# A conditioned state-space layer with experts: other order of the first loads, one table load in the prologue, batch 1's conditioning behind dt, and the last output projection spread over slots 13 to 15

### Which function is being tuned?

```python
def cond(x, ids, W, b, A, B):                  # 8 batches, an adapter of rank 16 for each
    return x @ W.T + b + 2.0 * (x @ A[ids].T) @ B[ids]

def attn(h, ...):                              # H = 1024, D = 2048, N = 16 states
    u, gate = split(h @ W_in.T)                # 2048 channels each
    u = silu(causal_conv(u, taps=4) + conv_b)
    dt, Bm, Cm = split(u @ Wx.T, [64, 16, 16]) # each one with its own rmsnorm
    delta = softplus(dt @ Wdt.T + dt_bias)
    state[t] = exp(delta[t] * A) * state[t-1] + (delta[t] * u[t]) * Bm[t]
    y[t] = sum_over_states(state[t] * Cm[t]) + u[t] * D
    return (y * silu(gate)) @ W_out.T

x = x + attn(cond(x, ids1, ...))
h = x @ base_W.T + base_b + adapter2(x, ids2)  # rank 16
w = top_2_of_8(softmax(h @ gate_w.T)), normalised to sum 1
x = x + sum_e w[e] * (h @ lora_A[e].T) @ lora_B[e].T     # 8 experts of rank 64
```

### Which lines change?

In the prologue the input of batch 0 is loaded first, then the adapter's first factor, then the first weight tile, then the adapter's rows; the adapter matmul waits for two loads only, and the first conditioning chunk waits for the rows and the evacuated adapter product just before its last matmul. ScalarE loads the table with Ln and Exp once ahead of the norm. The first two conditioning chunks of batch 1 stand behind the dt matmuls on TensorE, the gate of slot 0 stands ahead of the third, and the other five are in slot 0; ScalarE evacuates them behind the decays. The first B rows are loaded ahead of the second softplus.

In slots 124 to 127 (12 to 15 of the last batch) a part has 4, 5, 6 and 7 channel blocks (4 each before), from full tiles of 512 KB, two to a slot; the tail has 4, 3, 2 and 1 blocks left for the four pairs (4 each before). In slot 127 y of slot 126 is summed and gated right behind the last scan, and both last additions of planes are left to TensorE: eight identity matmuls in place of two, without GpSimd's last add and fold. In the tail the routing weights are transposed ahead of the last expert chunk, their broadcasts have four banks of their own, and the first expert output waits for one product at a time.

```diff
--- before.py
+++ after.py
@@ -187,7 +187,7 @@
...
     if i == 0:
-        tiles += [("cond", 1, m) for m in range(4, KH)]
+        tiles += [("cond", 1, m) for m in range(3, KH)]
     tiles += [("u", v, 0) for v in u_chunks(i)]
@@ -195,12 +195,12 @@
...
         part, k = part_job(i)
-        tiles += [("wo1", 2 * k, 0), ("wo1", 2 * k + 1, 0)] if part == 0 else [("wo2", k, 0)]
+        tiles += [("wo1" if part == 0 else "wo2", 2 * k, 0), ("wo1" if part == 0 else "wo2", 2 * k + 1, 0)]
     return tiles
...
-PRO_TILES = [("cond", 0, m) for m in range(KH)] + [("u", v, 0) for v in range(NC)] + [("cond", 1, m) for m in range(4)] + [
-    ("gate", 0, 0)]
+PRO_TILES = [("cond", 0, m) for m in range(KH)] + [("u", v, 0) for v in range(NC)] + [("cond", 1, 0), ("cond", 1, 1),
+    ("gate", 0, 0), ("cond", 1, 2)]
 TAIL_TILES = [("wo3", m, 0) for m in range(PAIRS)] + [("A", LAST, m) for m in range(EK)] + [
@@ -306,12 +306,20 @@
...
                 return quarter(m % 4)[:, 0:T]
-            return (ubank, gbank, ubank, late, gbank, late, gbank, late)[m][:, 0:T]
+            return (late, gbank)[m % 2][:, 0:T]
...
+        def wb_home(m):
+            return (late, gbank, ubank, small)[m][:, 0:T]
+        def part_home(i, h):
+            if i == CHUNKS - 1:
+                return ubank[:, h * T:(h + 1) * T]
+            return gbank[:, T:2 * T] if h else ubank[:, 0:T]
@@ -324,6 +332,7 @@
...
         cond_ld = sem("cond_ld")
+        condB_ld = sem("condB_ld")
         ffn_ld = sem("ffn_ld")
@@ -414,7 +423,7 @@
...
             if kind == "wo2":
-                return part_mm, PAIRS + a + 1
+                return part_mm, PAIRS + a // 2 + 1
             if kind == "wo3":
@@ -431,11 +440,10 @@
...
                 return cond_W[k]
-            if kind == "wo1":
-                return W_out[a, 0]
-            if kind in ("wo2", "wo3"):
-                lo = 0 if kind == "wo2" else KH // 2
-                return W_out[2 * a:2 * a + 2, 1, :, lo:lo + KH // 2, :].rearrange("m p k o -> p m k o")
+            if kind in ("wo1", "wo2"):
+                return W_out[a, 0 if kind == "wo1" else 1]
+            if kind == "wo3":
+                return W_out[2 * a:2 * a + 2, 1, :, KH // 2:, :].rearrange("m p k o -> p m k o")
             if kind == "wout":
@@ -468,7 +476,7 @@
...
                     sp.dma_start(dst, Wx[tile[2]]).then_inc(w_ld[n % W_RING], 16)
-                elif tile[0] in ("wo2", "wo3"):
+                elif tile[0] == "wo3":
                     sp.dma_start(wt[:, n % W_RING].rearrange("p (m k) o -> p m k o", m=2), tile_src(tile)
@@ -476,13 +484,23 @@
...
-            def load_cond(j):
+            def load_x(j):
+                sp.dma_start(xb[:, :, :], x[j]).then_inc(cond_ld, 16)
+            def load_factors(j):
                 rA = sp.value_load(idx_sb[0:1, j:j + 1], min_val=0, max_val=SLOTS - 1)
                 sp.dma_start(cA[:, :, 0:LR], cond_A[bass.ds(rA, 1)].rearrange("a p k r -> p (a k) r")).then_inc(cond_ld, 16)
-                sp.dma_start(xb[:, :, :], x[j]).then_inc(cond_ld, 16)
+                return rA
+            def load_rows(j, rA):
                 for g in range(GR):
                     sp.dma_start(cB[g * LRG:g * LRG + LR, :], cond_B[bass.ds(rA, 1)].rearrange("a r o -> r (a o)")
-                                 ).then_inc(cond_ld, 16)
+                                 ).then_inc(condB_ld, 16)
+            def load_cond(j):
+                rA = load_factors(j)
+                load_x(j)
+                load_rows(j, rA)
@@ -492,14 +510,15 @@
...
             sp.dma_start(idx_sb[:, B:2 * B], idx_cond2).then_inc(idx_ld, 16)
-            for t in PRO_TILES[0:2]:
-                load_tile(t)
+            load_x(0)
             sp.wait_ge(idx_ld, 32)
             sp.wait_ge(set_cond, 1)
-            load_cond(0)
-            for t in PRO_TILES[2:6]:
+            rA = load_factors(0)
+            load_tile(PRO_TILES[0])
+            load_rows(0, rA)
+            sp.dma_start(cond_bias[:, :], cond_b).then_inc(cbias_ld, 16)
+            for t in PRO_TILES[1:6]:
                 load_tile(t)
-            sp.dma_start(cond_bias[:, :], cond_b).then_inc(cbias_ld, 16)
             for dst, src in ((cb, conv_b), (D_sb, D_par), (lnw, ln_w), (one64, unit), (mean_w, mean_in), (ident, ident_in),
@@ -554,7 +573,7 @@
...
                 j = job[1]
-                pe.wait_ge(cond_ld, 16 * (2 + GR) * (j + 1))
+                pe.wait_ge(cond_ld, 32 * (j + 1))
                 for k in range(KH):
@@ -565,6 +584,9 @@
...
                     mm(o, wt[:, n % W_RING, k, :], xb[:, k, :], start=(k == 0), stop=False)
+                if m == 0:
+                    pe.wait_ge(condB_ld, 16 * GR * (j + 1))
+                    pe.wait_ge(*emptied(("la", j, 0)))
                 return mm(o, cB[:, m * P:(m + 1) * P], la[:, :], start=False, stop=True)
@@ -572,7 +594,7 @@
...
                     pe.wait_ge(pc_ev, KH + m - 1)
-                if j and m == 3:
+                if j and m == 0:
                     pe.wait_ge(*emptied(("dt", 0, 0)))
@@ -607,8 +629,6 @@
...
                 n = TILE_NO[("gate", i, 0)]
-                if i == 0:
-                    pe.wait_ge(pc_ev, KH + 3)
                 pe.wait_ge(*loaded(n))
@@ -670,15 +690,16 @@
...
                 for h in range(2):
-                    n = TILE_NO[("wo1", 2 * k + h, 0) if part == 0 else ("wo2", k, 0)]
-                    o = gbank[:, T:2 * T] if h else ubank[:, 0:T]
+                    n = TILE_NO[("wo1" if part == 0 else "wo2", 2 * k + h, 0)]
+                    o = part_home(i, h)
                     pe.wait_ge(*loaded(n))
-                    cs = range(8) if part == 0 else range(8, 12)
-                    for j, cc in enumerate(cs):
-                        w = wt[:, n % W_RING, j if part == 0 else h * 4 + j, :]
-                        last = mm(o, w, yg[:, (NC * LAST + cc) % Y_RING, :], start=(j == 0), stop=(j == len(cs) - 1))
+                    cs = 8 if part == 0 else 4 + k
+                    for j in range(cs):
+                        last = mm(o, wt[:, n % W_RING, j, :], yg[:, (NC * LAST + 8 * part + j) % Y_RING, :],
+                                  start=(j == 0), stop=(j == cs - 1))
                 last.then_inc(part_mm, 1)
@@ -824,7 +845,6 @@
...
             adapter(("la", 0, 0))
-            pe.wait_ge(*emptied(("la", 0, 0)))
             for m in range(KH):
@@ -839,17 +859,15 @@
...
             pe.wait_ge(*emptied(("la", 1, 0)))
-            pro_cond(1, 0)
             mean_square(("ms", 0, 0))
-            pro_cond(1, 1)
             pe.wait_ge(*emptied(("ms", 0, 0)))
...
             dt_proj(("dt", 0, 1))
+            pro_cond(1, 0)
+            pro_cond(1, 1)
+            gate_chunk(0)
             pro_cond(1, 2)
-            pro_cond(1, 3)
-            gate_chunk(0)
             for i in range(CHUNKS):
@@ -861,7 +879,7 @@
...
                 if i == 0:
-                    for m in range(4, KH):
+                    for m in range(3, KH):
                         pro_cond(1, m)
@@ -879,19 +897,32 @@
...
-            sum_states(CHUNKS - 1)
-            pe.wait_ge(mul_done, 4 * CHUNKS)
-            for m in range(KH):
+            i = CHUNKS - 1
+            pe.wait_ge(add_done, 3 * i + 1)
+            pe.wait_ge(yg_done, i)
+            for q in range(2, Q):
+                pe.wait_ge(mul_done, 4 * i + q + 1)
+                for k in range(NQ):
+                    last = mm(gbank[:, 0:T], ident[:, :], st[:, (4 * i + q) % ST_RING, k, :],
+                              start=(q == 2 and k == 0), stop=(q == 3 and k == NQ - 1))
+            last.then_inc(id_mm, 1)
+            def out_rest(m, cs):
                 n = TILE_NO[("wo3", m // 2, 0)]
-                if m >= 4:
-                    pe.wait_ge(t_ev, m - 3)
                 pe.wait_ge(*loaded(n))
-                for k in range(4):
-                    if m == 0 and k == 3:
-                        pe.wait_ge(yg_done, CHUNKS)
-                    last = mm(quarter(m % 4)[:, 0:T], wt[:, n % W_RING, (m % 2) * 4 + k, :],
-                              yg[:, (NC * LAST + 12 + k) % Y_RING, :], start=(k == 0), stop=(k == 3))
-                last.then_inc(t_mm, 1)
+                for c in cs:
+                    last = mm(quarter(m % 4)[:, 0:T], wt[:, n % W_RING, (m % 2) * 4 + c - 12, :],
+                              yg[:, (NC * LAST + c) % Y_RING, :], start=(c == 12 + m // 2), stop=(c == NC - 1))
+                return last
+            for m in range(4):
+                out_rest(m, range(12 + m // 2, NC - 1))
+            pe.wait_ge(yg_done, CHUNKS)
+            for m in range(4):
+                out_rest(m, range(NC - 1, NC)).then_inc(t_mm, 1)
+            for m in range(4, KH):
+                pe.wait_ge(t_ev, m - 3)
+                out_rest(m, range(12 + m // 2, NC)).then_inc(t_mm, 1)
             pe.wait_ge(t_ev, KH)
@@ -905,19 +936,24 @@
...
```

(69 more changed lines are left out.)

### What did one profiled run look like?

How to read it: one execution, slowest core, us unless ns; L and a number is a source line. 1 busy time by engine, 2 the same in 40 slices (tenths; PEclk the granted TensorE clock), 3 DMA queues, 4 the chain that set the end, 5 groups by cost and what they waited for, 6 DMA issues and landing times.

```text
span 2523.3 us, 30527 instructions
## 1 busy us (share of the span) xinstructions
PE 2261.6 (90%) x10128; PEld 1907.4 (76%) x10128; DVE 2234.2 (89%) x2104; ACT 1621.0 (64%) x3768; POOL 2122.8 (84%) x1092
## 2 busy tenths in 40 slices
PE   7988999999889998999979998899989877787878
PEld 6867877788678876788768887788767765676767
DVE  1379998999899998999989998999989999999892
ACT  1377667766677666776677666776667765775450
POOL 0089888998889988999889988899889998999880
PEclk9989999999899999999999998999999998899989
DMA  6463444444355443544445443544345322432332
GB/s 211 127 214 106 133 144 154 141 135 137 119 175 159 142 122 120 197 138 140 125 159 166 136 132 111 186 148 149 106 136 176 127 99 85 162 129 100 109 110 85
DMA packets 133114, 350.05 MB, mean 139 GB/s; under 512 B 38669, under 2 KB 43277, under 8 KB 131485
## 3 DMA queue, kind: packets, MB, share of 16 engines
q1 hardware_dynamic: 110190, 296.19, 36.6%
q10 hardware_dynamic: 22768, 51.93, 6.0%
HBM read 337.04 MB, written 11.02 MB: 138 GB/s over the span
## 4 chain that ended last, share of the span: by engine, by line
DVE 31%; PE 30%; ACT 14%; POOL 13%; issue 10%; ACTq 1%; DMA 0%; SPq 0%; DVEq 0%; POOLq 0%
DVE scan L1254 18%; ACT scan L1088 8%; POOL st L1478 7%; DVE st L1266 7%; PE ubank L614 5%; PE ubank L585 4%; POOL st L1486 4%; DVE ubank L1235 3%; PE gbank L567 3%; PE late L668 2%; PE scan L585 2%; PE late L701 2%; PE small L641 1%; ACT ubank L946 1%; PE scan L567 1%
## 5 line engine op out<-in xcount | busy, mean ns | idle before, releaser
L1478 POOL TENSOR_TENSOR st<-w_sb,bc 128x1024 f32<-128x1024 f32 x512 | 1199.2, 2358 | 150.8 <-PE gbank L631 138.1
L1254 DVE TENSOR_TENSOR_SCAN scan<-scan,st 128x1024 f32<-128x1024 f32 x512 | 1156.2, 2285 | 37.9 <-POOL st L1478 24.8
L1088 ACT ACTIVATE scan<-delta,A_sb 128x255 f32<-128x255 f32 x2048 | 846.0, 459 | 0.1
L1486 POOL TENSOR_TENSOR st<-st 128x1024 f32<-128x1024 f32 x256 | 603.6, 2358 | 53.9 <-DVE st L1266 43.2
L1085 ACT ACTIVATE scan<-iota 128x4 f32<-128x4 f32 x512 | 86.9, 170 | 671.8 <-DVE st L1266 650.5
L585 PE MATMUL ubank<-h,wt 128*128 128x256 f32 x1712 | 423.8, 404 | 94.8 <-ACT qg L1174 90.7
L614 PE MATMUL ubank<-h,wt 128*128 128x256 f32 x2048 | 476.9, 387 | 34.9 <-ACT qg L1174 29.3
L614 PEld LDWEIGHTS ubank<-h,wt 128*128 128x128 f32 x2048 | 397.6, 195 | 94.8 <-ACT qg L1174 32.7
L585 PEld LDWEIGHTS ubank<-h,wt 128*128 128x128 f32 x1712 | 346.3, 204 | 162.2 <-ACT qg L1174 110.2
L1266 DVE TENSOR_TENSOR st<-scan,bc 128x1024 f32<-128x1024 f32 x384 | 453.6, 1207 | 0.0
L668 PE MATMUL late<-yg,wt 128*128 128x256 f32 x1792 | 411.3, 389 | 39.3 <-DVE x L1291 33.2
(11 more groups left out here) (219 smaller groups left out, 2266.0 us busy)
## 6 DMA issues: line engine op xcount, KB each, us to landing
wt<-in_W_in SPq DMA_DIRECT2D x256, 512.0 KB, 3.6
wt<-in_W_out SPq DMA_DIRECT2D x128, 512.0 KB, 3.4
wt<-in_cond_W SPq DMA_DIRECT2D x64, 512.0 KB, 3.6
bc<-bc_rows ACTq DMA_DIRECT2D x64, 512.0 KB, 6.9
wt<-G_tiles SPq DMA_DIRECT2D x32, 512.0 KB, 3.7
wt<-in_ffn_B SPq DMA_DIRECT2D x20, 512.0 KB, 3.5
xb<-in_x SPq DMA_DIRECT2D x8, 1024.0 KB, 6.3
x<-in_x ACTq DMA_DIRECT2D x28, 256.0 KB, 4.0
```

Of the source, the lines that this page charges most:

```text
L1088: last = fn(t[:, k, 1:T], delta[:, c, 1:T], ACT.Exp, scale=A_sb[:, col:col + 1])
L1254: v_.tensor_tensor_scan(Tps[q % 2][:, :], Tps[q % 2][:, :], x_, 0.0, ALU.mult, ALU.add).then_inc(scan_done, 1)
L1478: tt(st[:, n % ST_RING, :, :], w_sb[:, i % 2:i % 2 + 1, :].to_broadcast([P, NQ, T]), bc[:, 0, q * NQ:(q + 1) * NQ, :], ALU.mult).then_inc( ...
L1486: tt(st[:, n % ST_RING, :, :], st[:, n % ST_RING, :, :], st[:, (n - 1) % ST_RING, :, :], ALU.add).then_inc(add_done, 1)
```

### What were the times without the change?

| | before |
|---|---|
| median of three runs | 2527.34 us |
| the profiled execution | 2525.12 us, span 2523.3 us |
| mean granted TensorE clock | 0.959 |
| TensorE busy | 2261.6 us (90%) |
| VectorE busy | 2234.2 us (89%) |
| GpSimd busy | 2122.8 us (84%) |
| ScalarE busy | 1621.0 us (64%) |
| chain that ended last | VectorE 31%, TensorE 30%, ScalarE 14%, GpSimd 13%, issue 10% |

### What did the forecast say?

TensorE was taken to bound the kernel where the change acts. Start 5, norm to slot 1 5 and tail 3 sum to 13 us off 2527.3, forecast 2514.5 us, 8 times in 10 between 2507 and 2521.

### Did it help?

Run time stayed within half a per cent, down by 0.35%.

| | before | after |
|---|---|---|
| median | 2526.74 us (6 runs) | 2517.53 us (6 runs, 2515.68 to 2520.61) |
| ratio | | 0.9965, 95% interval 0.9952 to 0.9977 |
| the profiled execution, span | 2525.12 us, 2523.3 us | 2518.47 us, 2516.7 us |
| mean granted clock of TensorE | 0.959 | 0.959 |
| y of slot 0 done (start of y_gate) | 169.83 us | 160.11 us |

The kernel is faster by 0.35%, about 9 us. The two profiled executions differ by less, 6.6 us.

The account below looks back on a forecast made before the run.

Parts of the forecast that it names:

- The start: First loads and adapter: adapter starts near 8 us, first conditioning chunk near 9.5; about 5 us come through the TensorE chain.
- The norm part: Norm to slot 1: first scan some 10 us earlier, of which about 5 us remain, as TensorE must finish conditioning chunks.
- the term for the idle norm: During the norm: TensorE, no longer filled by two conditioning chunks, idles for about 3.5 us.
- The saved idle time: Ahead of slot 0's gate: TensorE's idle 5.62 us is saved.
- the saved slow gate: Gate of slot 0: its slow start is saved, 6.41 us for work of 3.62 us.
- The tail: Last slots and tail: some 4.5 us gained, 0.5 by broadcasts, about 1.5 lost in slots 125 and 126; net about 3.
- The shorter rest: Tail: the rest shrinks from 32 products to 20 at 0.43 us each, 5.2 us saved; six more identity products cost 2.6.
- The slow start at its head: Tail: part of TensorE's slow start of 3.50 us goes.
- The earlier y: Tail: y of slot 126 comes 2 us earlier.
- The loss in slots 125 and 126: Slots 125 and 126: VectorE waits for the longer parts, about 1.5 us lost.
- The broadcasts: Tail: the changed broadcasts of the routing weights gain 0.5 us.
- The strongest way to the other side: Batch 1's conditioning behind dt delays slot 1, longer parts hold VectorE, early start eaten: near 2533 us; chance of slower 0.02.

### Why was the prediction right within its range and wrong in three of its terms?

The forecast was 13 us faster, at 2514.5 us; 9 us and 2517.53 us were measured. The main cause of the outcome is the new order of the first loads: alone, on the kernel before, it took 2519.84 us, 7.0 us less. The rest of the prologue adds about 2 us (2517.61 us with the whole prologue part), and the tail part nothing (2527.47 us alone, ratio 1.0003, interval 0.9993 to 1.0012). The total missed by no more than 4 us because the three parts missed to both sides: of the 5 + 5 + 3 us forecast, the first gave 7 us, the second 2 to 3 us, the third none. That it lay within the range of 2507 to 2521 us is in part luck.

**The start was forecast at 5 us: right in mechanism, a little small.** The adapter matmul waited for four loads of rows that its product doesn't need, issued behind 2 MB of others; TensorE is then the only chain until all u chunks are made, so every us arrives. The first conditioning chunk moved from 14.94 us to 9.48 us. The first u chunk (the first products behind all conditioning of batch 0) stands at 50.1 us on the mean of two traces with the old order and at 42.9 us on that of six with the new one, 7.2 us earlier. In the trace with the new order of loads alone a lead of 6.5 us there is 6.6 us at the y of slot 0. The sum took one trace's landing time as fixed, and it varies: 49.02 and 51.11 us with the old order, 41.98 to 44.62 us with the new.

**The norm part was forecast at 5 us and gave 2.7 us by the traces, about 2 us by the medians: the term for the idle norm was mis-sized.** By the medians, 2519.84 us with the new loads alone and 2517.61 us with the whole prologue part, it isn't clear of noise: the intervals of the two ratios overlap (0.9962 to 0.9987 and 0.9948 to 0.9976). The traces show it. The argument was that the first scan comes 10 us earlier but that TensorE's eight conditioning chunks hold back slot 1. That is what happens. The first scan came 11.0 us earlier relative to the u chunks (16.9 - 5.9), and then VectorE waited 7.64 us in slot 1. With 14 products taken out of those chunks, 6.0 us of work, the stretch from the u chunks to slot 1's gate shrank from 111.0 to 105.4 us. (The kernel as a whole took 6.8 us less, of which its trace shows 2.6 us in slot 13, a place that differs between traces with the full work too.) The saved idle time (5.62 us) and the saved slow gate (6.41 us down to 3.62 us) were right. The new idle time in the norm, put at about 3.5 us, was 3.1 us (1.48 + 1.59 us). The step that failed is that the norm's idle time was charged as idle time alone. Behind it TensorE's clock is low, as it was ahead of slot 0's gate before: the second pair of dt products took 1.33 to 1.71 us, where 0.86 us is its time at full clock, and the chunk behind it 4.65 to 5.51 us, where 3.45 us is. With the first pair (1.10 to 2.05 us) that is 1.8 to 3.4 us in each trace, about what is missing. In the change's own trace the account closes: 5.62 + 2.79 us saved and 0.34 us of idle time ahead of dt gone, 3.07 us of new idle time and 1.8 us of slow start paid, 3.9 us in all, and the stretch from the u chunks to slot 1's gate shrank from 114.1 to 110.2 us. The slow start wasn't removed, it moved. No run kept the clock up there, so the size of this part rests on the rows. Behind that gate the change loses a little more: GpSimd, whose wait ends with the sums of slot 0, is 7.8 us ahead (164.84 to 157.02 us) where ScalarE is 9.7 us ahead (163.07 to 153.35 us). The sums wait 1.47 us until ScalarE has emptied their bank of the last conditioning chunk, a step that the prediction didn't have; no run moved it.

**The tail was forecast at 3 us and gave none: one term was left out, one wasn't foreseen.** The shorter rest (20 products for 32) was counted as 5.2 us saved, with 2.6 us to pay for six identity products; with the other terms that makes 3.5 us, taken as 3. But six of the twelve products that leave the rest are in slot 127's own part, behind the same wait for slot 126's y. From that wait on, TensorE has 42 products before (8 in the part, 2 sums, 32 in the rest) and 42 after (14, 8, 20). What is saved is the wait for the additions and sums in between: that stretch took 21.19 us before (2463.61 to 2484.80 us) and 20.09 us after (2456.49 to 2476.58 us). The slow start at its head, of which a part was to go, stayed: at 0.43 us a product, 8 products take 5.24 us before, 1.8 us too long, and 14 products 7.97 us after, 1.9 us too long. The earlier y was right: slot 127's part starts 7.82 us after the slot's third scan before and 5.56 us after it now, 2.3 us. The loss in slots 125 and 126 was right too: slot 125 takes 18.2 us (from y to y) in place of 17.36 us with the prologue part alone, and slot 127's third scan comes 0.7 us later after slot 125's y. That leaves 1.8 us. The last expert stage takes it back: 15.71 us against 14.10 us, at a granted clock of 0.50 in its first 2 us. Traces of five kernels with the new parts and rest show it (15.54 to 15.78 us), those of three without show 14.10 us. It stays (15.78 us) when the broadcasts are put back as they were, and (15.54 us) when the stage waits for all products again. So it comes from the parts, the identity matmuls or the rest; which of them stays open. The broadcasts, forecast at 0.5 us, gave 0.06 us: the fourth expert chunk ends later by the transposition in front of it, and ScalarE evacuates that chunk before the transposed weights.

**The strongest way to the other side** was that batch 1's conditioning behind dt would eat the early start. It ate a part: of 11.0 us of earlier first scan 2.7 us are left at slot 1 on the mean.

What the two profiled executions lose between slots 92 and 123 (a lead of 9.6 us falls to 6.9 us) is not the tail part, and need not be the change at all: the kernel with the tail part alone, whose instructions there are those of before, loses 2.7 us there against the same trace, 1.7 us of it in slot 93. By the medians the change gains 9.2 us, as the prologue part alone does.

### What carries over to other kernels?

At the start of a kernel ask of each wait which bytes the next product really reads. Loads that only the last product of a group needs can land behind the first weight tile, and where one engine is the only chain behind it, each us arrives at the end. When an engine's filler work is moved so that another engine starts earlier, price the idle time it leaves with the slow start that follows, and ask what the filler's engine still has to do before the next meeting point: the first scan came 11 us earlier and 2.7 us of it stayed. When products move ahead of a wait, count the products from that wait to the end in both versions: 42 and 42 told that the shorter rest saved none.

### What did the runs show of the hardware?

- The granted clock of TensorE can fall at the start of a stage with hardly any idle time ahead of it. After the change TensorE idled 0.71 us and was then busy for 2.0 us with matmuls of 8 x 128 weights; the clock fell as the stage began (0.50 in 2498 to 2500 us). With the broadcasts put back as they were, TensorE does the same matmuls as before with the same pauses (0.46 and 0.51 us) in the last 21 us ahead of the stage, and the clock falls all the same (0.63 and 0.52 in the first two stretches), where it stayed at 1.00 before. So the last 21 us don't decide alone. The fall came in five traces with one order of work in slots 124 to 127 and in the rest, in none of three with the other. By an estimate from the granted clock in stretches of 2 us, the fall of the clock before that, in the wait for slot 126's y, lies about 41 us ahead of the stage in those five and about 46 us in the three. Order and distance went together, and which of them counts is open.
- The same code differs from one execution to the next at a few places only. The kernel with the tail part alone and the kernel before have the same instructions in slots 2 to 123. Their traces keep their distance within 0.3 us from slot 2 to slot 92, then it moves by 1.7 us in slot 93, 0.8 us in slot 106 and 0.6 us in slot 121, and by 0.4 us the other way in slot 113. Between kernels that differ only in the prologue or the tail, slot 13 takes 18.7 us in three traces, 20.4 us in one and 21.2 to 21.3 us in four (granted clock 1.00 in the first, 0.94 to 0.95 in the last); whether the prologue or chance decides there, no run shows. The difference of one trace against one other can be off by that much.
- With the same order of loads the first conditioning chunk took 4.24 to 6.74 us in six traces, 3.45 us being its time at full clock, though it started within 0.5 us of the same moment: the first slow start of the kernel alone spreads its time by 2.5 us.
